# Ten subtractions on VectorE instead of four, and five quotient buffers instead of three, in a gated cross-attention and FFN block

## The diff under test

Groups 6, 8, 9, 11, 13 and 15 join groups 17, 19, 21 and 23 in `ON_DVE`. The quotient gets two more buffers, which lie in `cs`, where the float32 context was; the first use of each waits until the context has been read. The two tiles `eb` of the last stage move into the place of `ln`, which is no longer read then, so that their own tile falls away.

```diff
+MORE_Y = 2
...
-    ON_DVE = [g for g in range(D0, G) if groups[g][3] == QW]
+    ON_DVE = [XG[1], XG[1] + 2] + [g for g in range(XG[1] + 3, G) if groups[g][3] == QW]
     SLICES = [1 if g in ON_DVE else 2 for g in range(G)]
...
-        eb = sb("eb", [P, 2, H], BF16)
+
+        ctx_room = cs[:, :, :, :].rearrange("p b c h -> p (b c h)")
+        ZZ = [zz[:, n, :] for n in range(YBUFS)] + [ctx_room[:, n * QW * P:(n + 1) * QW * P] for n in range(MORE_Y)]
+        eb = ln[:, 0:2, :]
...
-                if g >= YBUFS:
-                    dve.wait_ge(t_pool, sum(SLICES[:g - YBUFS + 1]))
+                if YBUFS <= g < len(ZZ):
+                    dve.wait_ge(cq_step, 2 * B)
+                if g >= len(ZZ):
+                    dve.wait_ge(t_pool, sum(SLICES[:g - len(ZZ) + 1]))
```

More of the change, by code:

```diff
@@ L312, in subtract @@
                     cols = slice(c * P, (c + w) * P)
-                    pool.tensor_tensor(tt[:, g % BUFS, cols], zz[:, g % YBUFS, cols], big[:, g % BUFS, cols],
+                    pool.tensor_tensor(tt[:, g % BUFS, cols], ZZ[g % len(ZZ)][:, cols], big[:, g % BUFS, cols],
                                        ALU.subtract).then_inc(t_pool, 1)
@@ L417, in divide @@
                 dve.wait_ge(scale_ready, g + 1)
-                if g >= YBUFS:
-                    dve.wait_ge(t_pool, sum(SLICES[:g - YBUFS + 1]))
+                if YBUFS <= g < len(ZZ):
+                    dve.wait_ge(cq_step, 2 * B)
+                if g >= len(ZZ):
+                    dve.wait_ge(t_pool, sum(SLICES[:g - len(ZZ) + 1]))
                 r = qr[:, g % BUFS, 0:n].unsqueeze(2).broadcast_to((P, n, P))
-                dve.scalar_tensor_tensor(out=zz[:, g % YBUFS, 0:n * P].rearrange("p (c e) -> p c e", e=P),
+                dve.scalar_tensor_tensor(out=ZZ[g % len(ZZ)][:, 0:n * P].rearrange("p (c e) -> p c e", e=P),
                                          in0=source(g).rearrange("p (c e) -> p c e", e=P), scalar=FP8_MAX, in1=r,
@@ L428, in subtract @@
                 cols = slice(units[g][0][3] * P, groups[g][3] * P)
-                dve.tensor_tensor(tt[:, g % BUFS, cols], zz[:, g % YBUFS, cols], big[:, g % BUFS, cols],
+                dve.tensor_tensor(tt[:, g % BUFS, cols], ZZ[g % len(ZZ)][:, cols], big[:, g % BUFS, cols],
                                   ALU.subtract).then_inc(t_dve, 1)
@@ L576, in large @@
                 wait_big_free(act, g)
-                act.activation(big[:, g % BUFS, 0:n], zz[:, g % YBUFS, 0:n], ACT.Copy, scale=BIG).then_inc(big_ready, 1)
+                act.activation(big[:, g % BUFS, 0:n], ZZ[g % len(ZZ)][:, 0:n], ACT.Copy, scale=BIG).then_inc(big_ready, 1)
             def move(g):
```

## The computation

```python
def _quant_dequant_fp8(x):            # x: (M, K); C = K // 128
    xr = x.reshape(M, C, 128)
    amax = jnp.max(jnp.abs(xr), axis=-1, keepdims=True)
    scale = jnp.maximum(amax, 0.0001) / 448.0
    q = (xr / scale).astype(jnp.float8_e4m3fn)
    return (q.astype(jnp.float32) * scale).reshape(M, K)

x = x + tanh(g_xattn) * (fake_quant(layernorm(x)) @ fake_quant(ctx))
D = quant(bf16(layernorm(x))) @ quant(W0).T + bias0      # W0: 1792 x 512
D = bf16(gelu(D))
E = quant(D) @ quant(W1).T + bias1                       # W1: 512 x 1792
x = x + tanh(g_ffn) * bf16(E)
```

## Where the time went without the edit

| | |
|---|---|
| median of 3 runs | 121.65 us (121.58 to 121.96) |
| the profiled execution | 122.61 us, its span 119.7 us |
| busy: TensorE, VectorE, ScalarE, GpSimd | 82.2, 91.8, 73.8, 79.0 us |
| subtractions on GpSimd (L313) | 46, 49.4 us busy |
| subtractions on VectorE (L429) | 4, 11.3 us busy |
| chain that ended last | GpSimd 34%, TensorE 20%, VectorE 20%, issue 16% |

### Profiler output for the unedited kernel

How to read it: one execution, slowest core, us unless ns; L and a number is a source line. 1 busy time by engine, 2 the same in 40 slices (tenths; PEclk the granted TensorE clock), 3 DMA queues, 4 the chain that set the end, 5 groups by cost and what they waited for, 6 DMA issues and landing times.

```text
span 119.7 us, 1783 instructions
## 1 busy us (share of the span) xinstructions
PE 82.2 (69%) x565; PEld 56.0 (47%) x566; DVE 91.8 (77%) x187; ACT 73.8 (62%) x119; POOL 79.0 (66%) x107
## 2 busy tenths in 40 slices
PE   0010599893402877999999999973320999999970
PEld 0010344360303755475766857652220767878750
DVE  0779999989999999766758586869999999344022
ACT  4007999929057888336988979997005737756510
POOL 3040000897804999999799999999951998967000
PEclk9999999999555555559999999999655559999998
DMA  3999998000000000000000000000000000020222
GB/s 76 347 376 367 371 387 352 6 0 0 0 0 0 5 0 0 0 0 0 3 8 0 0 0 5 3 0 0 0 0 0 0 5 0 0 88 0 88 88 88
DMA packets 4856, 7.97 MB, mean 67 GB/s; under 512 B 366, under 2 KB 2415, under 8 KB 4848
## 3 DMA queue, kind: packets, MB, share of 16 engines
q1 hardware_dynamic: 4848, 7.87, 18.4%
HBM read 6.82 MB, written 1.05 MB: 66 GB/s over the span
## 4 chain that ended last, share of the span: by engine, by line
POOL 34%; PE 20%; DVE 20%; issue 16%; DMA 4%; ACT 3%; SPq 1%; DVEq 0%; POOLq 0%
POOL tt L313 22%; POOL diag L303 11%; PE ebank L751 7%; PE abank L751 6%; DMA xs<-in_x 4%; DVE sbank L397 4%; DVE zz L421 3%; PE tbank L718 2%; DVE stats L336 2%; PE tbank L719 2%; DVE lq L351 2%; DVE tt L429 1%; ACT xb L569 1%; DVE xs L345 1%; DVE ln L357 1%
## 5 line engine op out<-in xcount | busy, mean ns | idle before, releaser
L313 POOL TENSOR_TENSOR tt<-zz,big 128x512 f16<-128x512 f32 (+1 forms) x46 | 49.4, 1093 | 26.5 <-ACT big L577 26.4
L718 PE MATMUL tbank<-diag,tt 128*128 128x128 bf16 x166 | 26.9, 250 | 20.6 <-ACT w0t L595 9.3
L303 POOL TENSOR_SCALAR_AFFINE_SELECT diag<-amf 128x512 bf16<-128x512 f32 (+1 forms) x50 | 30.1, 625 | 4.4 <-DVE amf L406 4.4
L577 ACT ACTIVATE big<-zz 128x1024 f16<-128x1024 f32 (+1 forms) x25 | 24.7, 989 | 12.3 <-DVE zz L421 12.3
L718 PEld LDWEIGHTS tbank<-diag,tt 128*128 128x128 f16 x166 | 18.3, 113 | 27.3 <-issue 15.4
L719 PE MATMUL tbank<-diag,big 128*128 128x128 bf16 x166 | 27.1, 251 | 0.0
L397 DVE TENSOR_REDUCE sbank<-w0s 128x8 f32<-128x1024 bf16 (+1 forms) x15 | 17.2, 1145 | 3.7 <-DMA w0s<-in_L_ffn_W 3.7
L719 PEld LDWEIGHTS tbank<-diag,big 128*128 128x128 f16 x166 | 18.9, 114 | 0.1
L421 DVE SCALAR_TENSOR_TENSOR zz<-w0s,sbank 128x1024 f32<-128x1024 bf16 (+1 forms) x15 | 17.0, 1137 | 1.6 <-POOL tt L313 1.6
L421 DVE SCALAR_TENSOR_TENSOR zz<-w1s,sbank 128x1024 f32<-128x1024 bf16 (+1 forms) x8 | 8.7, 1088 | 7.9 <-POOL tt L313 7.9
L429 DVE TENSOR_TENSOR tt<-zz,big 128x512 f16<-128x512 f32 x4 | 11.3, 2822 | 2.0 <-ACT big L577 2.0
(11 more groups left out here) (91 smaller groups left out, 120.0 us busy)
## 6 DMA issues: line engine op xcount, KB each, us to landing
cs<-in_ctx SPq DMA_DIRECT2D x4, 512.0 KB, 6.2
w0s<-in_L_ffn_W SPq DMA_DIRECT2D x7, 256.0 KB, 8.0
w1s<-in_L_ffn_W SPq DMA_DIRECT2D x4, 448.0 KB, 9.0
xs<-in_x SPq DMA_DIRECT2D x2, 512.0 KB, 4.4
out<-xs SPq DMA_DIRECT2D x3, 256.0 KB, 2.0
out<-xs SPq DMA_DIRECT2D x2, 128.0 KB, 1.8
prow<-in_L_xattn_x_scale SPq DMA_DIRECT2D x2, 0.0 KB
prow<-in_L_xattn_x_zp SPq DMA_DIRECT2D x2, 0.0 KB
```

Of the source, the lines that this page charges most:

```text
L303: pool.affine_select(out=diag[:, u % DIAGS, 0:w, :], in_=src, compare_op=ALU.is_equal, fill=0.0, base=0, pattern=[[0, w], [-1, P]], channe ...
L313: pool.tensor_tensor(tt[:, g % BUFS, cols], zz[:, g % YBUFS, cols], big[:, g % BUFS, cols], ALU.subtract).then_inc(t_pool, 1)
L577: act.activation(big[:, g % BUFS, 0:n], zz[:, g % YBUFS, 0:n], ACT.Copy, scale=BIG).then_inc(big_ready, 1)
L718: pe.matmul(dst, tt[:, q, cols], diag[:, u % DIAGS, c, :], start=True, stop=False)
```

## Forecast, written ahead of the run

GpSimd was taken to set the pace from about 45 to 80 us; two to three shut-outs at 2.5 us each, 5 to 7 us, partly hidden behind TensorE, outweighed its relief: 126.5 us, range 119.0 to 133.0.

## On the chip

The edit saved 6.9% of the run time.

The changed kernel takes 113.33 us (median of 4, 112.87 to 114.02) against 121.81 us for the kernel before beside it (121.58 to 122.1): 8.5 us less, ratio 0.931, 95% interval 0.925 to 0.936. On the chips of the experiments the kernel before itself spread from 117.2 to 124.7 us; each ratio given there compares the fast executions of both kernels alone, the medians take in all of them, and where the two differ both are given.

What follows compares the result with a forecast made beforehand.

Steps and rivals of the forecast that it cites:

- The reading of the long row: VectorE's 8.34 us subtraction at 80.58 us: shut out while GpSimd goes between instructions; GpSimd then idles 4.07 us awaiting the quotient.
- Not all six will be shut out ... I count two to three of the six, 5 to 7 us: Moved subtractions, about 45 to 80 us: two to three shut out, costing 5 to 7 us, partly hidden behind TensorE's work.
- one long and one short row: VectorE subtractions before the change: 8.34 us at 80.58 us, shut out; 1.25 us at 98.38 us, let in.
- once for each subtraction moved: Mid-kernel, VectorE divides for group g+2 only behind its subtraction of group g, so GpSimd runs dry each time, 4.1 us idle.
- The price of one shut-out, 2.5 us: Per two groups GpSimd needs 9.5 us with idle time, against 7.0 with gaps: 2.5 us lost per moved subtraction.
- its 118.8 us: The strongest way to the other side: VectorE slips into GpSimd's waits for TensorE, no shut-out; about 2.9 us less; faster 0.29.
- The relief: Six subtractions of 1.16 us moved take 7.0 us from GpSimd; shortening bounded by ScalarE's slack, about 2.9 us.
- ScalarE's slack: From 60 to 75 us ScalarE is busy 13.10 us of 15.00: 1.9 us in 15 bounds the gain.

## Afterwards

### Why the prediction was wrong

The forecast was 126.5 us, slower; the kernel took 113.3 us.

- **The main cause of the gain.** About 6 of the 8.5 us are a shut-out that the kernel before had and the changed one has not. In the kernel before, VectorE's subtraction of group 17 took 8.34 us, until GpSimd had run out of work; then GpSimd stood idle for 4.07 us. In the changed kernel that subtraction takes 0.68 us. With nothing moved, and VectorE's four subtractions replaced by products of the same size that read one input from PSUM, the kernel before fell from a median of 121.5 to 115.6 us, and its span from 119.7 to 113.5 us. The ratio of the two (0.972, interval 0.941 to 1.003) gives only 3.3 us and is not clear of 1, so the 6 us rest on the traces and the medians. With no subtraction on VectorE at all the kernel fell from 121.7 to 117.0 us (ratio 0.966, 0.958 to 0.974), though GpSimd had four subtractions, 4.6 us, more to do.
- **The reading of the long row was right.** The prediction took the 8.34 us as VectorE being shut out by an unbroken GpSimd. The product with one SBUF input at the same place takes 0.68 us, and in five traces with a subtraction of 8.3 us it ended 0.54 to 0.55 us after GpSimd's last instruction, a little less than the 0.69 us that it takes when nothing holds it. The Trainium skill (SBUF — State Buffer, "Who interferes with whom") says that a VectorE instruction with two SBUF inputs contends with a GpSimd instruction that reads SBUF, and that the shared ports are an exclusive lock. The traces agree, with 8.34 us for two SBUF inputs against 0.68 us for one.
- **The step that failed: "Not all six will be shut out ... I count two to three of the six, 5 to 7 us".** None of the six was: they took 0.68 to 1.13 us. The count was drawn from one long and one short row. It assumed that GpSimd would stay unbroken and run dry "once for each subtraction moved". In three of the six cases it did not stay unbroken: both engines wait for the same `big`, the operand that ScalarE writes; VectorE begins 0.05 us ahead, and GpSimd's subtraction takes 1.66 us instead of 1.16, half a microsecond instead of four. In the other three GpSimd had work ready, and VectorE still got in at the first end of a GpSimd instruction, after 0.1 to 0.6 us. The price of one shut-out, 2.5 us, was not too high: from GpSimd's subtraction of group 17 to that of group 19 the kernel before took 9.1 us, the kernel with no subtraction on VectorE 6.1, so 3.0 us more.
- **What was left out: the shut-out already there.** The prediction priced new ones and let the old one stand in the baseline, on its other side too: its 118.8 us was the relief alone. But the subtraction of group 17 began 0.16 us after GpSimd's of group 16 because both engines had started together: VectorE's quotient, which had waited 1.15 us for GpSimd's subtraction of group 15, began at 79.62 us, GpSimd's diagonals at 79.46. A change of GpSimd's pace can move that meeting. In the changed kernel it came 0.1 us before the end of a GpSimd instruction, and VectorE got in there.
- **The relief was sized rightly.** It was bounded at 2.9 us, by ScalarE's slack. Six subtractions moved brought 1.8 us against none on VectorE. All ten on VectorE, against four that can't be shut out, gave spans of 111.4 and 113.5 us, 2.1 us less, of which 1.3 us lie behind GpSimd's last subtraction and were not explained. Over the stretch with the six, the changed kernel's trace is 1.4 to 2.3 us shorter than those without them, for 7.0 us taken from GpSimd. That ScalarE's slack is what bounds it no run tested.
- **The buffers do next to nothing.** Five buffers with the old four groups: 121.7 us, with the long subtraction. Ten groups with three buffers: 113.34 us in the profiled execution, 114.4 us as the median.
- **What stays open.** Why a waiting VectorE gets in at one end of a GpSimd instruction and not at another. With the subtraction of group 17 begun a third of a microsecond later against GpSimd's it was shut out for 4.7 us and the kernel took 119.1 us; with that subtraction given to GpSimd, or read from PSUM, the 8.37 us came up at group 19 and the kernel took 118.6 and 118.1 us. The changed kernel, with five buffers and with three, shows no subtraction over 1.65 us; by which rule the six moved ones prevent the long one was not found, so the main part of the gain may be a meeting that falls well rather than a cure. Nor is there a trace of the kernel before in one of its executions near 117.5 us, so what these are stays open too.

### What to carry to other kernels

An instruction of VectorE that is many times as long as its equals, and ends just after GpSimd's run of work, is a loss that is already in the time; price what becomes of it before pricing what the change adds. Where VectorE feeds GpSimd, give work beside it to instructions with one SBUF input and the other in PSUM, as the kernel with four such instructions did (113.5 us against 119.7); an engine outside the pair should do as well, which no run here tested. Moving work between the two pays only what the meetings leave, here 3.6 us of span for ten subtractions of 1.16 us. A shut-out of an engine that nobody waits for, as the 10 us in the last stage, costs next to nothing.

### What the runs showed of the hardware that was not expected

- The block can outlast many instructions. VectorE's subtraction was held through some ten GpSimd instructions in a row (8.3 us), and a two-input instruction of the last stage took 10.3 us, while others got in at the first end of an instruction (1.25 us at 98.38 us of the kernel before, after 0.7 us of waiting).
- The loser need not be VectorE. Where VectorE began 0.05 us ahead, GpSimd's subtraction took 1.66 us instead of 1.16. Where VectorE got in at the end of a GpSimd instruction, the diagonal behind it took 1.12 us instead of 0.63 (at 80.71 us of the changed kernel).
- The meeting repeats to hundredths of a microsecond: 8.34, 8.34, 8.35, 8.37 and 8.37 us in five traces, at 0.13 to 0.19 us behind the start of GpSimd's subtraction. A short extra instruction of 0.42 us in the way made the kernel 2.6 us faster by the medians.
- TensorE idled through the shut-out (busy 2.06 of 7.00 us) and had a granted clock of 0.59 over the 10 us after it, between its levels of 1.2 and 2.4 GHz; the changed kernel had 1.00 there, and three other kernels without a long subtraction 0.87 to 0.98.
